# Attention with an interleaved shared FFN and routed experts: slot numbers of pair 14 one batch earlier, half a scatter moved into a wait, and up group 3 one step later

## The diff under test

It does three things. The numbering of pair 14 (`LAST_PAIR`: rows 28 and 29), which ran in b = 32, runs in b = 31: TensorE counts in step 0, VectorE takes and places along the batch, ScalarE's `exponent` closes the batch. `scatter` is split into `prepare` (indices and gates) and the indirect DMAs by halves; row 28 is loaded to the stage at the end of b = 31's transfers, its preparation and its first half go to GpSimd in b = 32 before the last router's ranks, the second half to the start of the expert phase. In every batch with FFN, up group 3 moves from step 4 to step 5, its tanh on ScalarE from step 5 to step 6, its gated unit on VectorE behind the query copies, its split on GpSimd behind the query's low part, and down group 0 from step 6 to the start of step 7's additions.

```diff
@@ -271,7 +271,17 @@
         for c in range(2):
             sp.dma_start(self.stages[:, p, c], rows).then_inc(self.stage_ld[p], 16)
 
-    def scatter(self, pool, i, p, xn_rows):
+    def scatter(self, pool, i, p, xn_rows, halves=(0, 1)):
+
+        g, J = self.nc.gpsimd, self.sh.J
+        if 0 in halves:
+            self.prepare(pool, i, p)
+        for c in halves:
+            for j in range(J):
+                g.indirect_dma_start(xn_rows, bass.IndirectOffsetOnAxis(ap=self.idx[p][:, c, j:j + 1], axis=0),
+                                     self.stages[:, p, c, j, :], None).then_inc(self.scattered[p], 16)
+
+    def prepare(self, pool, i, p):
 
         g, J = self.nc.gpsimd, self.sh.J
         hold(pool, self.passed, self.scattered[p], 16 * 2 * J * i)
@@ -289,10 +299,6 @@
         g.tensor_copy(self.stages[:, p, :, :, self.sh.D], self.gates[:, :, J * p:J * p + J]).then_inc(self.gate_in, 1)
         hold(pool, self.passed, self.idx_ready, 2 * i + p + 1)
         hold(pool, self.passed, self.gate_in, 2 * i + p + 1)
-        for c in range(2):
-            for j in range(J):
-                g.indirect_dma_start(xn_rows, bass.IndirectOffsetOnAxis(ap=self.idx[p][:, c, j:j + 1], axis=0),
-                                     self.stages[:, p, c, j, :], None).then_inc(self.scattered[p], 16)
 
 
 def attention_phase(nc, sh, rt, x, ctx, itok, att_b, rw, rb, out, xn_dram, slots_dram, ident, first_rows, first_w, first_split):
@@ -320,6 +326,7 @@
     TOKEN = sh.D + 1
     ZEROS = sh.SLOTS // (P * ZT)
     FIRST_ZEROS = sh.E - 2
+    LAST_PAIR = sh.B // 2 - 2
 
     with ExitStack() as st:
         sb = lambda n, s, d=F32: st.enter_context(nc.sbuf_tensor(n, s, d))
@@ -483,7 +490,16 @@
                 if prev:
                     sp.wait_ge(xn_done, xn_is)
                     sp.wait_ge(xn_token, x2_is)
+                if prev:
                     sp.dma_start(rows_of(xn_dram, before), xn[:]).then_inc(xn_st, 16)
+                if cur and not nxt:
+                    last_stage(0)
+
+            def last_stage(p):
+                row = 2 * LAST_PAIR + p
+                sp.wait_ge(rt.scattered[p], 16 * 2 * J * LAST_PAIR)
+                sp.wait_ge(xn_st, 16 * (row + 1))
+                rt.load_stage(sp, p, rows_of(xn_dram, row * S))
 
             sp.dma_start(n_i[:], itok.rearrange("b o -> (b o)").partition_broadcast(P)).then_inc(const_ld, 16)
             with nc.allow_non_contiguous_dma(reason="256 values once"):
@@ -562,15 +578,18 @@
                     g.tensor_scalar(ve2[:], mv2[:, :, 1], EPS, None, ALU.add).then_inc(ve2_ready, 1)
                     pool.wait_ge(ve2_ready, b)
                     g.tensor_tensor(rstd2[:], ve2[:], neghalf[:], ALU.pow).then_inc(rstd2_ready, 1)
+                if prev and not cur:
+                    pool.wait_ge(zero_st, 16 * (2 * LAST_PAIR + 2))
+                    rt.scatter(pool, LAST_PAIR, 0, slots_dram[0:sh.SPARE0, :], halves=(0,))
                 if nxt2:
                     pool.wait_ge(qf_ready, J * (b + 3))
                     hold(pool, passed_pool, m_turned, QB * (b + 1))
                     g.memset(q_tok[p][:, :, :, C_MH:C_ML + 1].bitcast(F32), 0.0).then_inc(q_tok_ready, 1)
                 split_h(2)
-                split_h(3)
                 if nxt2:
                     pool.wait_ge(q_tok_ready, 4 * (b + 2) + 3)
                     g.tensor_tensor(part(q_tok[p], 2), q_heads[p], part(q_tok[p], 0).bitcast(F32), ALU.subtract).then_inc(q_tok_ready, 1)
+                split_h(3)
 
                 if feed:
                     hold(pool, passed_pool, xnT_ready, b)
@@ -669,9 +688,15 @@
                           zero=True, feed=True, ffn=True, fin=True):
                 b = 2 * i + p
 
+                final = cur and not nxt
+
                 def place(part):
-                    if old and p == 0:
+                    if old and p == 0 and cur:
                         rt.place(dve, i - 2, part)
+                    if final and part == 1:
+                        rt.take(dve, LAST_PAIR, tp[:, 0, COUNTS:])
+                    if final:
+                        rt.place(dve, LAST_PAIR, part - 1)
 
                 def gated_unit(hc):
                     if ffn:
@@ -761,7 +786,8 @@
                         v.tensor_scalar(xn[:, j, 0:sh.D], x2[1 - p][:, j, :], mv2[:, j, 0:1], rstd2[:, j:j + 1],
                                         ALU.subtract, ALU.mult).then_inc(xn_done, 1)
                 place(5)
-                gated_unit(3)
+                if final:
+                    rt.place(dve, LAST_PAIR, 5)
                 if nxt:
                     maximum(b + 1, 1 - p, 3)
                 if nxt2:
@@ -770,16 +796,17 @@
                     for k in range(2):
                         v.tensor_copy(part(q_tok[p], k), q_heads[p]).then_inc(q_tok_ready, 1)
 
+                gated_unit(3)
                 if nxt:
                     maximum(b + 1, 1 - p, 4)
                 if prev:
                     dve.wait_ge(logit_done, b)
-                    if pair and p == 1:
+                    if pair and p == 1 and not final:
                         dve.wait_ge(rt.counted, i)
                     v.tensor_tensor(logits[:, bass.ds(J * (b - 1), J), :],
                                     tp[:, 1, 0:J * sh.E].rearrange("p (j e) -> p j e", j=J),
                                     rb_sb[:].unsqueeze(1).to_broadcast([P, J, sh.E]), ALU.add).then_inc(logit_ready, 1)
-                if pair and p == 1:
+                if pair and p == 1 and not final:
                     rt.take(dve, i - 1, tp[:, 1, COUNTS:])
                 if prev:
                     full = [P, J, E, E]
@@ -833,10 +860,10 @@
                         cols = slice(k * W_PART, (k + 1) * W_PART)
                         a.copy(w_hi[:, cols], first_w[0][:, cols]).then_inc(w_hi_ready, 1)
                 for s in range(U):
-                    if s == 7 and old and p == 0:
+                    if s == 7 and old and p == 0 and cur:
                         rt.exponent(act, i - 2)
-                    if ffn and s in (1, 2, 4, 5):
-                        act.wait_ge(fup_done, HC * (b - 2) + (1, 2, 4, 5).index(s) + 1)
+                    if ffn and s in (1, 2, 4, 6):
+                        act.wait_ge(fup_done, HC * (b - 2) + (1, 2, 4, 6).index(s) + 1)
                         a.activation(ft[:], ff[:, 0, :], ACT.Tanh, scale=0.5).then_inc(ft_ready, 1)
                     if cur:
                         wait_for(act, pv_done, G * b + s // 2 - 1)
@@ -874,6 +901,8 @@
                         act.wait_ge(pv_done, G * b + 2)
                         wait_for(act, o_turned, J * b)
                         a.copy(pairs(oT, 0), pairs(pv, 0)).then_inc(oT_ready, 1)
+                if cur and not nxt:
+                    rt.exponent(act, LAST_PAIR)
 
             nc.scalar.preload_act_table(ACT.Exp)
             act.wait_ge(zero_ready, 1)
@@ -999,6 +1028,9 @@
                         pe.wait_ge(k_tok_ready, 5 * (b + 2))
                         wait_for(pe, q_rows_ready, q_is)
                         turn(k_tok[q], 0, 0, k_turned)
+                    elif cur:
+                        pe.wait_ge(q_rows_ready, m_is + 4)
+                        rt.count(pe, LAST_PAIR, tp[:, 0, COUNTS:])
 
                 def turns1():
                     if nxt:
@@ -1018,14 +1050,13 @@
                                 if nxt:
                                     pe.wait_ge(q_rows_ready, q_is + 1)
                                 elif cur:
-                                    pe.wait_ge(q_rows_ready, m_is + 4)
+                                    pe.wait_ge(rt.taken, LAST_PAIR + 1)
                                 else:
                                     pe.wait_ge(xnT_ready, b - 1)
                             elif cur:
                                 pe.wait_ge(qm_rows_ready, m_is + 3)
                             else:
                                 pe.wait_ge(logit_ready, b - 1)
-                                pe.wait_ge(rt.taken, B // 2 - 1)
                             for g in range(G):
                                 last = t.transpose(tp[:, j, g * P:(g + 1) * P], oT[:, g, j * P:j * P + P], ident[:])
                             last.then_inc(o_turned, 1)
@@ -1091,7 +1122,7 @@
                                 last = t.matmul(tp[:, 1, j * sh.E:(j + 1) * sh.E], xnT[:, c, j * P:j * P + P], rw_sb[:, c, :],
                                                 start=(c == 0), stop=(c == 1))
                         last.then_inc(logit_done, 1)
-                    if pair and p == 1:
+                    if pair and p == 1 and nxt:
                         rt.count(pe, i - 1, tp[:, 1, COUNTS:])
 
                 def turns6():
@@ -1125,10 +1156,10 @@
                 step(1, after=[turns1] + up(1))
                 step(2, [turn_o], [turns2])
                 step(3, [], [turns3] + up(2))
-                step(4, [turns4], up(3))
-                step(5, [turns5])
```

(19 more changed lines are left out.)

## The computation

```python
def reference(x, ctx, itok, b, sw1, sw2, sw3, ew1, ew2, ew3, rw, rb):   # x 32x256x256, ctx 32x256x512
    # 16 heads of 16; no projections: the halves of ctx are keys and values
    k, v = split(ctx, 2, axis=2)
    logits = einsum('bhqd,bhkd->bhqk', heads(layernorm(x)) * 16 ** -0.5, heads(k)) + b
    x = x + softmax(where(key < itok, logits, logits - 1e12)) @ heads(v)
    t = layernorm(x)                                                     # 8192 tokens
    shared = (silu(t @ sw1) * (t @ sw2)) @ sw3                           # 256 -> 512 -> 256
    probs = softmax(t @ rw + rb)                                         # 8 experts, top 2, gates normalized
    routed = sum over the two experts of gate * ((silu(t @ ew1[e]) * (t @ ew2[e])) @ ew3[e])
    return x + shared + routed
```

## Where the time went without the edit

| | |
|---|---|
| time, median of 3 | 1681.87 us (1680.95 to 1682.06) |
| the profiled execution | 1682.09 us |
| its span | 1680.3 us |
| TensorE matmuls, busy | 1568.8 us, 93% |
| VectorE, busy | 1234.8 us, 73% |
| ScalarE, busy | 971.7 us, 58% |
| GpSimd, busy | 903.6 us, 54% |
| chain that ended last | PE 33%, ACT 3%, DVE 2% |

### Profiler output for the unedited kernel

One profiled execution on the slowest core, in us unless ns is written; L12 is line 12 of the kernel. 1 busy time (PEld: TensorE's weight loads), 2 busy tenths in 40 slices (PEclk: granted clock), 3 DMA queues, 4 the chain that ended last, 5 costly groups with the idle time before them and its releaser, 6 DMA issues. The chain is left out here.

```text
span 1680.3 us, 40714 instructions
## 1 busy us (share of the span) xinstructions
PE 1568.8 (93%) x12580; PEld 1306.1 (78%) x12580; DVE 1234.8 (73%) x2925; ACT 971.7 (58%) x1814; POOL 903.6 (54%) x1338
## 2 busy tenths in 40 slices
PE   5999999899999999999999867999999999999998
PEld 3677777777777777777777556988888888889997
DVE  6888888888888888888888764556565565656775
ACT  3765555555565556556556624555555555556675
POOL 6445666666576575666666464343443434435444
PEclk9999999999999999999999878999999999999999
DMA  5323323323232242232332447666666656657884
GB/s 214 121 77 97 114 83 125 101 90 130 82 120 99 82 138 88 99 121 82 122 98 82 141 158 200 157 141 142 164 145 153 146 141 166 141 136 184 207 222 97
DMA packets 164489, 218.56 MB, mean 130 GB/s; under 512 B 12492, under 2 KB 123596, under 8 KB 164428
## 3 DMA queue, kind: packets, MB, share of 16 engines
q1 hardware_dynamic: 136684, 181.20, 33.2%
q0 software_dynamic: 27744, 36.59, 13.0%
HBM read 141.09 MB, written 76.66 MB: 130 GB/s over the span
## 5 line engine op out<-in xcount | busy, mean ns | idle before, releaser
L1304 POOL DMA_INDIRECT out_rows<-y_out,idx x150 | 236.0, 1574 | 384.3 <-ACT y_out L1435 334.8
L659 DVE TENSOR_REDUCE negm<-s_ps 128x2 f32<-128x512 f32 x512 | 328.4, 682 | 23.7 <-PE s_ps L910 20.5
L846 ACT ACTIVATE prob<-st_ps 128x512 f32<-128x512 f32 x512 | 279.9, 604 | 38.5 <-PE st_ps L922 31.8
L858 ACT CAST k_rows<-tp 128x512 fp32r<-128x512 f32 x128 | 75.3, 588 | 190.8 <-PE tp L896 190.8
L1499 DVE TENSOR_TENSOR w_lo<-w_raw,w_hi 128x1024 fp32r<-128x1024 f32 x132 | 160.5, 1225 | 29.1 <-ACT w_hi L1424 29.1
L1380 PE MATMUL y<-w_hi,h_hi 128*128 128x256 f32 x600 | 171.4, 286 | 9.3 <-DVE h_lo L1511 9.3
L1380 PE MATMUL y<-w_lo,h_hi 128*128 128x256 f32 x600 | 169.6, 283 | 0.0
L1380 PE MATMUL y<-w_hi,h_lo 128*128 128x256 f32 x600 | 169.6, 283 | 0.0
L951 PE MATMUL ff<-fx_hi,w_hi 128*128 128x256 f32 x448 | 140.2, 313 | 26.6 <-DVE fh L683 26.5
L910 PE MATMUL s_ps<-k_rows,q_rows 64*128 64x256 f32 x1024 | 141.2, 327 | 24.5 <-DVE negm L659 21.5
L294 POOL DMA_INDIRECT slot_rows<-stages,idx_s x128 | 130.9, 1022 | 58.0 <-issue 30.4
(11 more groups left out here) (211 smaller groups left out, 4393.2 us busy)
## 6 DMA issues: line engine op xcount, KB each, us to landing
w_raw<-in_L_ffn_ew SPq DMA_DIRECT2D x129, 512.0 KB, 4.7
slot_rows<-zeros SPq DMA_DIRECT2D x43, 516.0 KB, 9.6
stages<-xn_rows SPq DMA_DIRECT2D x64, 258.0 KB, 5.0
c_in<-in_ctx SPq DMA_DIRECT2D x32, 512.0 KB, 4.3
rows<-slot_rows SPq DMA_DIRECT2D x28, 516.0 KB, 4.3
xn_rows<-xn SPq DMA_DIRECT2D x32, 258.0 KB, 2.5
x_in<-in_x SPq DMA_DIRECT2D x32, 256.0 KB, 4.4
x_res<-in_x SPq DMA_DIRECT2D x32, 256.0 KB, 2.7
```

Source lines behind the costliest of these rows:

```text
L659: v.tensor_reduce(negm[:, j, mine], s_ps[:, a * HALF:(a + 1) * HALF].rearrange("p (h s) -> p h s", h=2), AX.X, ALU.max, negate=True).then_ ...
L846: a.activation(prob[:, s % 4, cols], st_ps[:, cols], ACT.Exp).then_inc(exp_done, 1)
L1304: g.indirect_dma_start(out, bass.IndirectOffsetOnAxis(ap=idx[p][:, c:c + 1], axis=0), y_out[p][:, c, :], None, compute_op=ALU.add).then_in ...
```

## Forecast, written ahead of the run

The prediction took TensorE to set the pace in the attention loop and GpSimd's row of scatters to set the end of the hand-over. Gains of 15 + 6 = 21 us gave 1661 us, 8 in 10 between 1651 and 1674.

## On the chip

The kernel needs nearly the same time, 0.41% less.

| | before | after |
|---|---|---|
| time, median | 1681.63 us (6 runs, 1679.89 to 1683.31) | 1674.72 us (6 runs, 1670.65 to 1680.15) |
| ratio | | 0.9959, 95% interval 0.9944 to 0.9973 |
| the profiled execution | 1682.09 us | 1680.15 us, the longest of the six |
| its span | 1680.3 us | 1677.8 us |

The change won 6.9 us, a third of the 21 us forecast. The page of the kernel after shows where to look: TensorE's matmuls are busy for 1582.2 us, where they were busy for 1568.8 us before, with the same 12580 matmuls. The profiled execution is the longest of the six, at a mean granted clock of 0.971; the median of the six is 0.976, so this profile shows the clock's part larger than the median execution had it.

The account below looks back on a forecast made before the run.

Parts of the forecast that it names:

- 15 us from the attention loop: Attention loop: 15 us kept of TensorE's 26.5 us waits for fh, about 0.5 us in each of 28 batches.
- 6 us from the hand-over: Hand-over, end set by GpSimd's row of scatters: about 9 us leave the chain, at most 8.4 won, 6 taken.
- That up group 3, one step later, no longer waits for fh: Attention loop: TensorE has a step of attention while VectorE finishes fh, so most of 26.5 us goes.
- That VectorE takes part of it back: Attention loop: step 5's earlier scores wait for negm instead, above all in even batches; 15 of 26.5 us kept.
- That time not waited is time won: Attention loop: the 15 us kept of the 26.5 us wait entered the 21 us sum as time won.
- That row 28's preparation and two scatters fit into GpSimd's wait of 5.32 us: Hand-over: two scatters of row 28 with their gates fit GpSimd's 5.32 us wait for the last router.
- That batch 31 gets 1 to 2 us longer by the numbering put into it: Batch 31, before the hand-over: the bookkeeping put into it lengthens it by 1 to 2 us.
- That row 30's numbers and loads bound the gain: Hand-over: row 30 needs pair 15's numbers, limiting the gain to 8.4 us; earlier loads may not follow fully.
- The way to a slower kernel: Attention loop: tanh, fh and step 6's maximum too tight, negm wait +1 us in 28 batches, 1689 us; slower 0.07.

## Afterwards

### Why the prediction was only partly right

The forecast was 1661 us (1651 to 1674) from 1681.9 us, 15 us from the attention loop and 6 us from the hand-over. The time fell from 1681.63 to 1674.72 us. The main cause of the shortfall is TensorE's clock: the loop's change took away waits, and most of that was lost again to more stretches at half the clock. With the loop's part of the change alone (up group 3, down group 0 and their tanh, gated unit and split moved) the kernel took 1678.13 us, 3.7 us won of the 15; with the hand-over's part alone (pair 14 numbered early, row 28's scatter split) it took 1680.12 us, 1.7 us won of the 6. Together that is 5.4 of the 6.9 us, which their intervals allow.

- **That up group 3, one step later, no longer waits for fh, the gated hidden values that VectorE forms: right.** The wait fell from 26.5 to 0.7 us between 60 and 920 us. The reason given was not: fh is not the input of the next up group, which reads fx and the weights and writes ff, the buffer in PSUM. It waits for fh because VectorE, forming fh, must have read ff before ff is written again. The price of the wait is the same.
- **That VectorE takes part of it back: right, and nearly in size.** The wait for negm, the row maxima of the scores, rose from 17.2 to 31.7 us, and TensorE's waits fell by 11.3 us in all, where the forecast kept 15 us.
- **That time not waited is time won: wrong, and this is the main cause of the shortfall.** The sum held TensorE's matmuls at their old durations. But the move put step 5's attention matmuls between up groups 2 and 3, a stretch without FFN matmuls that grew from 3.4 to 5.0 us, and at its end the granted clock now fell from 2.4 to 1.2 GHz for some 3.4 us in 9 batches of the profile, in none before. Counted over the loop, 16 falls against 9 took back 11.9 us of full clock, all that the waits had given in that profile, which is of the longest of six executions. With the loop's part alone it was 14 falls: 12.2 us less waiting, 8.5 us more lost to the clock, 3.7 us won by the measured times. With six filler matmuls put into the stretch of each batch on top of that, about 20 us of work without use, none of the falls there was left, the mean granted clock rose from 0.974 to 0.980, and the kernel became 3.3 us faster still, where filled waits alone would have left it 6 us slower. The Trainium skill, "TensorE: Matmul & The Clock Gate", says under "Part 1: The HAM clock gate" that the clock has two states, 1.2 and 2.4 GHz, set by how busy TensorE has lately been. On the two levels the trace agrees, with 1.00 ahead of the fall shown and 0.53 over the window that holds nearly all of it; ahead of that fall TensorE had been busy for 5.6 of 6.4 us.
- **That row 28's preparation and two scatters fit into GpSimd's wait of 5.32 us: wrong.** They took 7.6 us (970.44 to 978.05 us), of which 2.1 us passed between the two scatters without a wait that the profile names. The kernel before already showed it: the same steps took 8.9 us there (977.12 to 986.06 us), with the same 2.1 us and a wait of 1.3 us for the row's load, and the forecast itself counted about 9 us for them. The last ranks came 2.3 us late, and with them the start of the expert phase for every engine. With only the preparation left in that wait, the ranks came 2.3 us earlier and the last scatter 0.7 us earlier, both counted from the last router. The Trainium skill, "DMA: Bandwidth & Descriptors", says under "SWDGE vs HWDGE vs iDMA" that a DMA issued by GpSimd has its descriptors computed on GpSimd itself. The trace fits that, each of these scatters holding GpSimd for 0.96 us or more.
- **That batch 31 gets 1 to 2 us longer by the numbering put into it: right,** 18.5 us from router to router against 17.0 us.
- **That row 30's numbers and loads bound the gain: right, but the 6 us taken for it were too many.** GpSimd waited 1.04 us for the numbers and 2.47 us for the row's load. Counted from the last router, the numbers came 2.5 us later than before, most of it by the late ranks, and the load was issued only when the two scatters of row 28 left for the expert phase had landed. From the last router to the last scatter it took 35.7 us against 39.1 us, 3.3 us less; with the 1.5 us of batch 31 taken off, 1.9 us are left, near the 1.7 us that the hand-over's part won alone. After the first routed rows had landed, the weights' load came last: ScalarE waited 3.44 us for it.
- **The way to a slower kernel, a negm wait longer by 1 us in each batch:** it grew by 14.5 us in 28 batches, half of that, and did not outweigh what was won.

What stays open is what in the longer stretch brings the clock down, the attention matmuls or TensorE's waits between them, as the filler changed both. It also stays open why the clock falls in some batches and not in others with the same stretch, and why it differs from run to run of one kernel: the kernel with the loop's part alone ran from 1675.21 us (mean clock 0.976) to 1682.24 us (0.968).

### What to carry to other kernels

When TensorE sets the pace, a wait that is taken away counts only if the matmuls keep their clock: before moving dense groups of matmuls, look at what is left standing alone between them, waits included, and after the move compare the matmuls' durations and the granted clock, not only the waits. Work that is put into another engine's wait has to be added up with all its steps, preparation and issue included; what runs over delays whatever stands behind that wait, here a whole phase. Where a transfer chain is shortened, look for what comes in second (numbers, loads, weights) before taking the full price.

### What the runs showed of the hardware

The granted clock can fall for 3.4 us in a loop in which TensorE is busy for 5.6 of 6.4 us, as it was between 598.0 and 604.4 us ahead of one of the falls. And useless matmuls can pay: with 168 of them, 20 us of TensorE's time, the kernel that has the loop's part of the change alone became 3.3 us faster, 1674.86 against 1678.13 us.
